# Ring of four, six late down products, and masks on TensorE in two more blocks

**Profiler page.** The page is one execution under the profiler, slowest core; times in us unless marked ns, Lnnn a source line. Parts: engine busy times, 40 slices in busy tenths (PEclk is TensorE's granted clock), DMA queues, the critical chain, the costliest instruction groups (busy, mean ns, idle before and its releaser), DMA issues.

```text
span 383.3 us, 6864 instructions
## 1 busy us (share of the span) xinstructions
PE 367.3 (96%) x2012; PEld 251.7 (66%) x2012; DVE 281.7 (73%) x767; ACT 237.6 (62%) x476; POOL 283.9 (74%) x336
## 2 busy tenths in 40 slices
PE   8989989999999999999999999999999999999992
PEld 8765534654555654445467887778878888788871
DVE  5998997986977887455468865859767687567764
ACT  4658865795655667753964557856575645665652
POOL 6215847399999998997689785899937997396651
PEclk9999999999999999999999999999999999999999
DMA  7159872903205006000000000010000000010000
GB/s 233 33 77 187 145 178 50 196 21 60 26 2 84 3 2 86 1 4 2 2 3 0 1 0 2 0 31 1 0 0 2 27 3 0 0 29 0 0 1 27
DMA packets 12690, 14.55 MB, mean 38 GB/s; under 512 B 1520, under 2 KB 9136, under 8 KB 12656
## 3 DMA queue, kind: packets, MB, share of 16 engines
q1 hardware_dynamic: 12096, 13.36, 18.3%
q10 hardware_dynamic: 560, 0.77, 0.6%
HBM read 6.26 MB, written 1.05 MB: 19 GB/s over the span
## 4 chain that ended last, share of the span: by engine, by line
PE 72%; POOL 8%; ACT 6%; issue 5%; DVE 4%; DMA 2%; SPq 1%; ACTq 0%; POOLq 0%; DVEq 0%
PE ps L1367 10%; PE ps L1368 10%; PE ps L1369 10%; PE ps L1485 6%; PE ps L1467 6%; POOL probs L898 5%; PE ps L1568 5%; PE ps L1498 5%; PE ps L1570 5%; PE ps L1571 5%; PE ps L1508 3%; PE ps L1518 2%; DMA raw<-in_ffn_w_up 2%; ACT probs L1096 2%; ACT normed_p L1037 2%
## 5 line engine op out<-in xcount | busy, mean ns | idle before, releaser
L971 POOL TENSOR_TENSOR silu<-silu,cwb 128x512 f32<-128x512 f32 x80 | 102.5, 1294 | 33.1 <-ACT silu L1124 28.3
L1096 ACT ACTIVATE probs<-ps 128x512 f32<-128x512 f32 (+1 forms) x152 | 78.6, 580 | 37.9 <-PE ps L1485 17.6
L898 POOL TENSOR_TENSOR probs<-probs 128x1024 f32<-128x1024 f32 (+3 forms) x56 | 92.3, 1673 | 8.1 <-PE ps L1498 7.8
L1330 DVE TENSOR_TENSOR ps<-silu,ps 128x512 f32<-128x512 f32 (+1 forms) x84 | 57.8, 693 | 20.8 <-POOL silu L971 18.9
L1124 ACT ACTIVATE silu<-ps 128x512 f32<-128x512 f32 x80 | 47.7, 597 | 36.8 <-PE ps L1369 27.5
L1338 DVE TENSOR_TENSOR h_lo<-ps,h_hi 128x512 fp32r<-128x512 f32 x80 | 54.3, 685 | 21.0 <-ACT h_hi L1136 20.5
L1256 DVE TENSOR_REDUCE nmax_h<-ps 128x1 f32<-128x512 f32 (+3 forms) x96 | 59.7, 674 | 12.3 <-PE ps L1470 6.8
L1136 ACT ACTIVATE h_hi<-ps 128x512 fp32r<-128x512 f32 (+1 forms) x84 | 49.9, 598 | 27.7 <-DVE ps L1330 26.6
L1367 PE MATMUL ps<-xT_hi,w_hi 128*128 128x512 f32 x164 | 65.6, 400 | 0.2 <-ACT silu L1124 0.2
L1368 PE MATMUL ps<-xT_lo,w_hi 128*128 128x512 f32 x164 | 64.3, 392 | 0.0
L1369 PE MATMUL ps<-xT_hi,w_lo 128*128 128x512 f32 x164 | 64.2, 391 | 0.0
(11 more groups left out here) (195 smaller groups left out, 512.4 us busy)
## 6 DMA issues: line engine op xcount, KB each, us to landing
qst<-q_hi SPq DMA_DIRECT2D x14, 256.0 KB, 5.6
qst<-q_lo SPq DMA_DIRECT2D x7, 256.0 KB, 6.9
x_sb<-in_attn_x SPq DMA_DIRECT2D x4, 256.0 KB, 6.1
raw<-in_ffn_w_gate SPq DMA_DIRECT2D x5, 192.0 KB, 7.0
raw<-in_ffn_w_up SPq DMA_DIRECT2D x5, 192.0 KB, 7.3
raw<-in_ffn_w_down SPq DMA_DIRECT2D x5, 192.0 KB, 7.3
kst<-k_hi SPq DMA_DIRECT2D x6, 128.0 KB, 3.3
result<-x_sb SPq DMA_DIRECT2D x3, 256.0 KB, 2.3
```

The lines of the kernel that those rows point to most:

```text
L898: nc.gpsimd.tensor_tensor(into, into, probs[:, BUF[n, kt], j:end, cols], ALU.add).then_inc(added, 1)
L971: nc.gpsimd.tensor_tensor(silu[:, k % HRING, :], silu[:, k % HRING, :], cwb[:, m % 2, t // ET, :], ALU.mult).then_inc(scaled_ready, 1)
L1096: nc.scalar.activation(probs[:, BUF[n, kt], j:j + w, at:at + cols], bank(full)[:, 0:w * cols].rearrange("p (w c) -> p w c", w=w), ACT.Exp) ...
L1330: nc.vector.tensor_tensor(up, silu[0:rows, k % HRING, :], up, ALU.mult).then_inc(h_ready, 1)
```

**Timings so far.**

| | before |
|---|---|
| median of 3 runs | 387.68 us |
| the profiled execution, own time | 385.38 us |
| its span | 383.3 us |
| TensorE busy | 367.3 us (96%) |
| VectorE busy | 281.7 us (73%) |
| ScalarE busy | 237.6 us (62%) |
| GpSimd busy | 283.9 us (74%) |
| TensorE busy, 0 to 40 us | 36.67 us |
| TensorE busy, 240 to 360 us | 119.99 us of 120 |
| TensorE busy, 360 us to the end at 383.3 | 15.98 us |
| masking matmuls on TensorE (L1470) | 32 |
| granted TensorE clock, mean | 0.998 |

**Computes.**

```python
x = x + layernorm(attn(layernorm(x), wq, wk_down, wv_down, wk_up, wv_up, wo))
x = x + layernorm(ffn(layernorm(x), ...))
# x: (2, 1024, 128) float32
# attn: 8 query heads of 128, 2 key/value groups of latent width 32, causal softmax
scores = where(causal, einsum('bqhrd,bkhd->bhrqk', q, k) * 128 ** -0.5, min)
y = einsum('bhrqk,bkhd->bqhrd', softmax(scores), v) @ wo
# ffn: sigmoid router, top 6 of 32 experts in 2 of 4 groups; all experts are computed and weighted
g = einsum('th,ehi->tei', x, w_gate)
u = einsum('th,ehi->tei', x, w_up)
routed = einsum('te,teh->th', cw, einsum('tei,eih->teh', silu(g) * u, w_down))
shared = silu(x @ shared_w_gate) * (x @ shared_w_up) @ shared_w_down
out = routed + shared + 0.1 * anchor      # 16 anchor experts of width 32, one per token
```

**Modification.** The rings have four places instead of three, so they cover twelve instead of nine of the sixteen rows of the memory beneath. The last six down products get a rank behind every gate and up product of the plan. In the first pass, the causal mask of the two wider diagonal tiles was added by VectorE inside its maximum in all blocks but the first; now it is so from the fourth block on, and the second and third block get it, as the first does, by a matmul of the identity with the mask (L1470) into the same bank. The moments of the later chunks (`xn_mom`) follow other steps in the plan, and the plan's landing times, one threshold for changing TensorE's tile form, and the seed are other ones.

```diff
--- before.py
+++ after.py
@@ -52,7 +52,8 @@
 SUM_FROM = {TPC: (0, 2), 2 * TPC: (0, 2, 5)}
 PARTS = ((0, 2), (2, REP))
 QRING = 3
-HRING = 3
+HRING = 4
+LATE_DOWNS = 6
 WSPLITS = [list(range(0, MT, 3)), list(range(0, MT, 3)), list(range(0, MT, 3))[::-1]]
 OVER_K = 2 * CH // P
 ROUTE = (("POOL", 90), ("DVE", 120), ("POOL", 25), ("POOL", 95), ("POOL", 65), ("DVE", 25), ("POOL", 145), ("DVE", 50), ("DVE", 90), ("DVE", 90),
@@ -101,7 +102,7 @@
 def masked_by_max(ev):
 
     _, n, i, _, h, wide = ev
-    return h == BLOCKS[n][1] and wide == 1 and n > 0
+    return h == BLOCKS[n][1] and wide == 1 and n > 2
 
 
 def on_diagonal(n, kt):
@@ -161,12 +162,13 @@
 WARM = 14
 HOLD = 6
 SECOND = 0.9
+MOM_AFTER = {1: (("xn_nrm0",),), 2: (("xT_lo", 0),), 3: (("q0_lo", REP - 1),)}
 ROUTE_RANK = (5.5, 100, 121, 142)
 ROUTE_PACE = (0.3, 1.2, 1.2, 1.2)
 HOP = 10
 TILED = ("pv", "ones")
-TILE_IN, TILE_OUT, TILE_STAY, TILE_SHY = 10, 19, 0.3, 0.5
-SEED, WOBBLE = 11, 0.04
+TILE_IN, TILE_OUT, TILE_STAY, TILE_SHY = 10, 19, 0.3, 0.4
+SEED, WOBBLE = 62, 0.04
 PE_DEPTH = 17
 DMA_START = 200
 DMA_TIME = {"q_hi_dma": 390, "q_dma": 195, "q_far_dma": 195, "k_hi_dma": 170, "k_dma": 85, "s_dma": 30, "load": 60, "store": 80, "tail_store": 40}
@@ -280,7 +282,9 @@
     step("landing", ("small_in",), 300, 0)
     step("landing", ("x_first",), 60, 0.1)
     step("landing", ("wq_landed",), 200, 0.2)
-    step("landing", ("late_in",), 500, 0.3)
+    step("landing", ("late_in",), 150, 0.3)
+    for c in range(1, NCH):
+        step("landing", ("x_in", c), 85, 0.3 + 0.1 * c)
     step("PE", ("warm",), 560, 0, bank=1, until=("warm",))
     step("POOL", ("consts",), 220, 0)
     step("ACT", ("unit_rows",), 170, 0, ("w_load",))
@@ -318,7 +322,7 @@
     fed = {}
     for c in range(1, NCH):
         rank = 1.8 if c == 1 else c + 0.9
-        step("DVE", ("xn_mom", c), 126, rank, ("late_in",), ("xn_nrm", c - 1), ("xT_lo", 0) if c == 1 else ("q0_lo", REP - 1))
+        step("DVE", ("xn_mom", c), 126, rank, ("x_in", c), ("xn_mom", c - 1), *MOM_AFTER[c])
         step("POOL", ("xn_rstd", c), 170, rank, ("xn_mom", c))
         step("ACT", ("xn_nrm", c), 165, rank, ("xn_rstd", c), ("xT", c - 1), c == 1 and ("q0_hi", REP - 1))
 
@@ -440,7 +444,7 @@
             step("DVE", ("h", k), 69, rank - 1, ("silu", k), ("u", k))
         step("ACT", ("hi", k), 60, rank - 2, ("h", k), k >= HRING and ("down", k - HRING), *(lies_over(HRING + k) if k < HRING else []))
         step("DVE", ("lo", k), 69, rank - 2, ("hi", k), *(lies_over(2 * HRING + k) if k < HRING else []))
-        step("PE", ("down", k), 68 if t != SHARED else 45, rank - 3, ("lo", k), k >= 1 and ("down", k - 1), bank=0 if t else 1, until=("fin_copy", m) if m < NCH - 1 else ("tail_copy", 1))
+        step("PE", ("down", k), 68 if t != SHARED else 45, rank - 3 if k < NU - LATE_DOWNS else 100 + NU, ("lo", k), k >= 1 and ("down", k - 1), bank=0 if t else 1, until=("fin_copy", m) if m < NCH - 1 else ("tail_copy", 1))
     for m in range(NCH - 1):
         rank = 100 + MT * m + MT + 1
         step("ACT", ("fin_copy", m), 60, 0, ("down", MT * m + MT - 1), m >= 1 and ("fin_T", m - 1))
```

**Effect.** Change in run time: -0.82%.

The changed kernel takes 383.67 us (median of 6 runs, 383.45 to 384.96); the kernel before, on the same chip and in 6 runs, 386.94 us. The ratio is 0.9918, with a 95% interval of 0.9902 to 0.9934: 3.3 us less, where 1.5 us less was forecast, and just outside the range given.

A forecast was written before the change was run, and what follows sets the result against it. The prediction took TensorE, busy for 367.3 of 383.3 us, to bound the kernel nearly everywhere. Its terms, end, masks and moments, summed as 387.7 - 1.4 + 0.3 - 0.4 = 386.2 us, with a range of 383.9 to 388.3 us.

The forecast's parts named there:

- the rest of the new order: Remaining changes in the order of steps: counted as nothing, with 1 us of spread either way.
- The end: Last routed units: down products moved later start the last chain earlier and fill TensorE's wait of 1.11 us; 1.4 us gained.
- The ring: Fourth place in the ring: lets the late down products move at the end, gives nothing in the saturated stretch before.
- The masks: Sixteen maxima lose the mask: VectorE saves 2.8 us, TensorE pays about 1.6 us, nearly cancelling; 0.3 us lost.
- The earlier moments of the later chunks: They take VectorE work out of a full stretch, worth 0.4 us.

The follow-up runs named there:

- the attention part alone: The changed kernel with a ring of three and no late down products, keeping the new attention order and masks: 384.79 us, ratio 0.9956 to the kernel before.
- the units' part alone: The kernel before with only the ring of four and the six late down products added; attention order, masks and seed kept: 386.15 us, ratio 0.9983.

**Why the prediction was right in direction and too small.**

The forecast was 1.5 us less, from 387.7 to 386.2 us; measured were 3.3 us less, from 386.94 to 383.67 us. 0.7 us of the distance between 386.2 and 383.67 is only the starting value, 387.68 us from three runs where six gave 386.94.

The main cause of the 3.3 us: the new seed, moments, landing times and threshold gave the steps of attention another order on the engines, and that order is worth about 2 us. With the order of attention and the masks alone the kernel took 384.79 us against 386.85. The masks' operation isn't what did it: alone, in the old order, it left the time at 386.69 us. With the change complete but for the seed of the plan's wobble the kernel took 388.20 instead of 383.67 us: 4.5 us hang on which of the near-equal orders was drawn. The prediction had counted "the rest of the new order" as nothing, with 1 us of spread. That is the step that failed. It had taken TensorE to idle only at the end and a little in the first 80 us; in the trace it read, TensorE was idle for another 2.9 us between 80 and 240 us. What the new seed does with the old moments and landing times was not tried, so the order as a whole is shown as the cause, not the share of each of its inputs.

At an equal clock the new order is shorter. From the first matmul with the query weights to the copy of the first chunk's finished sums, in traces without a fall of TensorE's clock on the way, the old order took 235.06 and 235.44 us, and 235.83 us with the sixteen masks on TensorE; the new order, with these masks, took 233.59 and 234.24 us. The medians of the runs without a fall agree with that: 386.24 us for the kernel before, 384.76 us for the attention part alone, 383.62 us for the whole change. The wait that moved most is that of the values' product's weight loads for exponentials, 8.2 us before (longest 1.8) and 5.6 us after (longest 0.6). That it is this wait which shortens attention was not tested.

The clock goes along with it. TensorE's granted clock fell from 2.4 to 1.2 GHz for a few microseconds in a second trace of the kernel before, at 10.5 and again at 27.6 us, and each fall put the matmuls behind it back by 1.1 to 1.2 us. 37 of 52 runs of the kernel before had a mean clock below 0.994, and took 387.05 us, 0.8 us more than the others; with the new attention order it was 6 of 18 runs (the changed kernel and the attention part alone together), with the old seed all 12. The difference of 386.72 us for all 52 runs and 386.24 us for those without a fall, about 0.5 us, is an estimate of the clock's share in the gain. With the old seed it is larger: the three runs with the highest clock took 385.97 us, the other nine 388.66 us. The prediction had read one execution, of clock 0.998, in which nothing of this shows. What brings a fall about stays open: waits of 0.2 to 1.0 us stood ahead of each one, but two of them, of 0.68 and 0.31 us, stand in the first trace of the kernel before as well, with no fall behind them, and in the changed kernel with its masks back on VectorE a wait of 0.79 us for the query weights was over at 7.13 us and the clock stayed up until 25 us.

The end: right mechanism, size too large. Moving the last down products behind the last gate and up products was to save 1.4 us. With this part alone, the time between the copy of the third chunk's sums and the last copy fell from 43.82 to 42.86 us, that is 0.96 us. The last routed unit's chain did start 1.4 us earlier: measured from the third chunk's copy, its `h` starts at 38.60 us in place of 40.03. But its `lo` was held up on VectorE, which worked off the `lo` of the unit before, and then the `h` of the shared unit; that one ran until 372.66 us, though the `hi` that the `lo` needs had ended at 372.10. 0.48 us were lost there, nearly the whole difference of the 1.43 us and the 0.96 us. The Trainium skill, PSUM — Partial Sum Buffer, section "Engine vs sequencer instructions", states that VectorE's queue is strictly first in, first out; the trace agrees with that.

The ring: nothing was expected of the fourth place before the end. With the units' part alone the stretch from the first to the third chunk's copy took 90.46 instead of 90.61 us, so 0.15 us; close to the nothing that was forecast.

The masks: that the swap nearly cancels was right, and both of its terms were read too large. In the old order with only the operation changed, the kernel took 386.69 us against 386.85 (ratio 1.0004, 0.9986 to 1.0021). TensorE's cost is 1.4 us (busy 367.3 to 368.7), forecast 1.6. VectorE's relief is 0.7 us (281.7 to 281.0), forecast 2.8: the durations of the maximum and of the read of its accumulator were added up, 717 + 137 ns, but in the timeline the next maximum starts together with the read, at 103.00 us. All sixteen were also priced at 512 columns, where eight have 384. With 716 against 680 ns and 575 against 545 ns, the mask itself costs a maximum some 30 ns. In the new order the swap is worth at most some 0.6 us (384.29 to 383.67), within overlapping intervals.

The earlier moments of the later chunks, counted as 0.4 us, were not tried by themselves; they are part of what made the new order, and their own share stays open, as does that of the threshold for changing the tile form.

**What to carry to other kernels.**

When a change draws a new static order for engines that are all nearly full, the order itself is a term, and here (4.5 us between two seeds, falls of the clock included) the largest one: give it a width, and judge the operations inside it by holding the order fixed and swapping only what is emitted. Look at the mean clock of many runs before trusting one trace as the kernel's usual one, and look in a quiet trace for the same wait before calling a wait the reason of a fall. Measure a stage from the first instruction behind the last landing, as a DMA that lands half a microsecond later can hide a gain of that size. Where work is moved to shorten a tail, follow the last chain through each engine's queue, since what was freed on one engine can lie in front of it on the next.

**What the runs showed of the hardware.**

- TensorE's granted clock falls in an otherwise full kernel on one core: in one execution 0.53 as the mean of 10.50 to 13.90 us and of 27.60 to 31.00 us, where the stretch between is at 0.99. The matmul step doubles from 0.23 to 0.43 us. The Trainium skill, TensorE: Matmul & The Clock Gate, section "What's actually happening", has just the two levels of 1.2 and 2.4 GHz, which agrees with these matmul steps.
- Waits of several tenths of a microsecond do not decide it: TensorE waited 0.67 and 0.31 us at the same two matmuls in both executions of the kernel before (0.68 and 0.31 in the other), and the clock fell behind them in one only.
- Whether it falls differs from run to run of one kernel: the means lie between 0.982 and 0.998 over 52 runs of the kernel before, and the times between 385.5 and 388.8 us.
- A masking matmul (128x128 weights in bf16 and 128 columns) put behind a score matmul into the same bank costs TensorE 86 ns (1.4 us for sixteen, from one pair of traces), where its record shows a duration of 231 ns.
- The record of a maximum's accumulator read on VectorE, 0.14 us long, overlaps the next maximum: both start at 103.00 us.
- The query weights' DMA let its first matmul start at 6.97 us in one execution of the kernel before and at 8.26 us in another, and between these two in the six traces of the other kernels.
